# Self-attention heads: own PSUM bank for the row of maxima, one exponential, a larger GpSimd share

## The diff under test

The PSUM tensors are laid out anew: the turned scores have one tensor of three banks, bank 7 is for the row of maxima alone, and bank 6 takes the outputs of every head (two banks by turns before). The row now waits for the copy of the row before, and the turned scores wait for the exponentials. The exponential is one instruction over 1280 columns without a bias; the shift that the bias gave is added to the maxima. The scaling of the maxima is two `tensor_tensor` operations with constant tiles in SBUF in place of one `tensor_scalar`. GpSimd takes the last 896 columns of the remainders and VectorE the first 384.

```diff
-        ln_p = sb("ln_p_s", [P, 1])
+        units = sb("units", [P, 2, QT])
...
-        bank = [ctx.enter_context(nc.psum_tensor(f"bank{i}", [P, 512], F32)) for i in range(8)]
+        low_banks = [ctx.enter_context(nc.psum_tensor(f"bank{i}", [P, 512], F32)) for i in range(3)]
+        turned_scores = ctx.enter_context(nc.psum_tensor("turned_scores", [P, 3, 512], F32))
+        high_banks = [ctx.enter_context(nc.psum_tensor(f"bank{i}", [P, 512], F32)) for i in (6, 7)]
+        bank = [b[:] for b in low_banks] + [turned_scores[:, i, :] for i in range(3)] + [b[:] for b in high_banks]
+        O_BANK, ROW_BANK = bank[6], bank[7]
+        shift = math.log(P_SCALE) * Q_SCALE * Q_SCALE * math.sqrt(DS) / M_UNIT
...
-        POOL_AT = P_COLS - 512
+        POOL_AT = P_COLS - 896
...
+                nc.gpsimd.memset(units[:, 0, :], -1.0 / M_UNIT).then_inc(units_set, 1)
+                nc.gpsimd.memset(units[:, 1, :], shift).then_inc(units_set, 1)
...
                     pe.wait_ge(m_ready, n + 1)
                     if n >= 1:
-                        pe.wait_ge(s_exp, n)
+                        pe.wait_ge(row_set, n)
                     for t in range(QT):
-                        i = add(bank[5][0:1, t * P:(t + 1) * P], m16[:, n, t:t + 1], keep.ident16[:], t == 0, True)
+                        i = add(ROW_BANK[0:1, t * P:(t + 1) * P], m16[:, n, t:t + 1], keep.ident16[:], t == 0, True)
                     i.then_inc(r_ready, 1)
 
                 def head_scores_turned(n):
                     pe.wait_ge(row_set, n + 1)
+                    if n >= 1:
+                        pe.wait_ge(s_exp, n)
...
-                    at = bank[6 + n % 2][:, 0:QT * (DS + 1)].rearrange("p (t n) -> p t n", n=DS + 1)
+                    at = O_BANK[:, 0:QT * (DS + 1)].rearrange("p (t n) -> p t n", n=DS + 1)
                     pe.wait_ge(s_low, n + 1)
                     pe.wait_ge(s_low_pool, n + 1)
-                    if n >= 2:
-                        pe.wait_ge(s_norm, n - 1)
+                    if n >= 1:
+                        pe.wait_ge(s_norm, n)
...
-                    nc.scalar.activation(QS[3 * DS:3 * DS + 1, n, :], bank[5][0:1, :], ACT.Copy,
-                                         scale=-1.0).then_inc(row_set, 1)
+                    nc.scalar.activation(QS[3 * DS:3 * DS + 1, n, :], ROW_BANK[0:1, :], ACT.Copy).then_inc(row_set, 1)
...
-                    for b in range(3):
-                        cols = slice(b * 512, min((b + 1) * 512, P_COLS))
-                        i = nc.scalar.activation(p32[:, n % 2, cols], bank[3 + b][:, 0:cols.stop - cols.start], ACT.Exp,
-                                                 bias=ln_p[:], scale=1.0 / (Q_SCALE * Q_SCALE * math.sqrt(DS)))
-                    i.then_inc(s_exp, 1)
+                    nc.scalar.activation(p32[:, n % 2, :], turned_scores[:].rearrange("p b n -> p (b n)")[:, 0:P_COLS],
+                                         ACT.Exp, scale=1.0 / (Q_SCALE * Q_SCALE * math.sqrt(DS))).then_inc(s_exp, 1)
...
-                    nc.vector.tensor_scalar(m16[:, n, :], mx[:, n, :], 1.0 / M_UNIT, None, ALU.mult).then_inc(m_ready, 1)
+                    nc.vector.tensor_tensor(mx[:, n, :], mx[:, n, :], units[:, 0, :], ALU.mult).then_inc(m_scaled, 1)
+                    dve.wait_ge(m_scaled, n + 1)
+                    nc.vector.tensor_tensor(m16[:, n, :], mx[:, n, :], units[:, 1, :], ALU.add).then_inc(m_ready, 1)
```

More of the change, by code:

```diff
@@ L818, in self_attention @@
                                                      sem("row_set"))
+        units_set, m_scaled = sem("units_set"), sem("m_scaled")
         st_ready, s_exp, s_high, s_low, s_low_pool = (sem("st_ready"), sem("s_exp"), sem("s_high"), sem("s_low"),
@@ L863, in _ @@
             def _(pool):
-                nc.gpsimd.memset(ln_p[:], math.log(P_SCALE)).then_inc(small_set, 1)
                 nc.gpsimd.memset(V[:, :, :, DS:DS + 1], KV_SCALE).then_inc(small_set, 1)
+                nc.gpsimd.memset(units[:, 0, :], -1.0 / M_UNIT).then_inc(units_set, 1)
+                nc.gpsimd.memset(units[:, 1, :], shift).then_inc(units_set, 1)
+                pool.wait_ge(units_set, 2)
+                pool.wait_ge(small_set, 1)
+                nc.gpsimd.memset(KS[3 * DS:3 * DS + 1], M_UNIT).then_inc(small_set, 1)
                 pool.wait_ge(small_set, 2)
-                nc.gpsimd.memset(KS[3 * DS:3 * DS + 1], M_UNIT).then_inc(small_set, 1)
-                pool.wait_ge(small_set, 3)
                 for n in range(HS):
@@ L977, in weigh @@
                     i.then_inc(av_ready, 1)
-                pe.wait_ge(small_set, 3)
+                pe.wait_ge(small_set, 2)
                 pe.wait_ge(masks_loaded, 32)
@@ L1034, in exps @@
                         act.wait_ge(s_low_pool, n - 1)
-                    for b in range(3):
-                        cols = slice(b * 512, min((b + 1) * 512, P_COLS))
-                        i = nc.scalar.activation(p32[:, n % 2, cols], bank[3 + b][:, 0:cols.stop - cols.start], ACT.Exp,
-                                                 bias=ln_p[:], scale=1.0 / (Q_SCALE * Q_SCALE * math.sqrt(DS)))
-                    i.then_inc(s_exp, 1)
-                act.wait_ge(small_set, 3)
+                    nc.scalar.activation(p32[:, n % 2, :], turned_scores[:].rearrange("p b n -> p (b n)")[:, 0:P_COLS],
+                                         ACT.Exp, scale=1.0 / (Q_SCALE * Q_SCALE * math.sqrt(DS))).then_inc(s_exp, 1)
+                act.wait_ge(small_set, 2)
                 row(0)
@@ L1120, in norm @@
                                             ALU.mult).then_inc(s_norm, 1)
+                dve.wait_ge(units_set, 2)
                 maxima(0)
```

## The computation

```python
def _L0_attn_ref(x, Wq, Wk, Wv, Wo):
    ...
    q = _rope_embed(q)
    k = _rope_embed(k)
    scores = jnp.einsum('bhqd,bhkd->bhqk', q, k) / jnp.sqrt(jnp.asarray(Dh, x.dtype))
    ...
    scores = scores + causal
    attn = jax.nn.softmax(scores, axis=-1)
    out = jnp.einsum('bhqk,bhkd->bhqd', attn, v)
    out = out.transpose(0, 2, 1, 3).reshape(B, S, Dm)
    return out @ Wo.T
...
    x = x + _L0_xattn_ref(_layernorm(x, axis=-1), ctx_768, ...)
    x = x + _L0_attn_ref(_layernorm(x, axis=-1), ...)
    x = x + _L0_ffn_ref(_layernorm(x, axis=-1), ...)
```

## Baseline

| | |
|---|---|
| time, median of 3 runs | 1960.54 us (1960.4 to 1960.92) |
| profiled execution | 1961.64 us, span 1959.5 us |
| mean granted TensorE clock | 0.981 |
| granted clock, 1744 to 1776 us | 1.00 |
| busy share: PE, DVE, ACT, POOL | 93%, 62%, 68%, 61% |
| copies of the row (L1027) start at | 1760.66, 1764.63, 1768.59 us |
| exponentials of one head (L1037) | 1.61 us |
| last head's values divided (L1118) | 1788.62 us |

### Its profile

One profiled execution on the slowest core, in us unless ns is written; L12 is line 12 of the kernel. 1 busy time (PEld: TensorE's weight loads), 2 busy tenths in 40 slices (PEclk: granted clock), 3 DMA queues, 4 the chain that ended last, 5 costly groups with the idle time before them and its releaser, 6 DMA issues. The chain is left out here.

```text
span 1959.5 us, 55999 instructions
## 1 busy us (share of the span) xinstructions
PE 1825.9 (93%) x23976; PEld 1306.4 (67%) x23976; DVE 1218.3 (62%) x1912; ACT 1327.1 (68%) x1676; POOL 1196.4 (61%) x603
## 2 busy tenths in 40 slices
PE   6879999999999999999999999999999988867798
PEld 3447777777777777777777777777777664355665
DVE  6986667666766676667666666666651123677752
ACT  5647776777677767776777777777778860677653
POOL 4537776777677767776677767777789980022112
PEclk9989999999999999999999999999999999988899
DMA  7300000000000000000000000000002100153223
GB/s 228 111 5 2 6 6 2 2 6 6 2 2 6 6 2 6 6 2 2 6 6 2 2 6 2 2 2 2 2 3 87 63 3 22 28 188 137 55 34 55
DMA packets 35457, 54.63 MB, mean 28 GB/s; under 512 B 3072, under 2 KB 19072, under 8 KB 35216
## 3 DMA queue, kind: packets, MB, share of 16 engines
q1 hardware_dynamic: 32528, 46.08, 7.1%
q0 software_dynamic: 2688, 4.98, 1.9%
HBM read 43.97 MB, written 6.03 MB: 26 GB/s over the span
## 5 line engine op out<-in xcount | busy, mean ns | idle before, releaser
L322 POOL TENSOR_TENSOR pl<-p,ph 128x1024 f16<-128x1024 f32 x512 | 1083.5, 2137 | 407.4 <-ACT ph L566 407.1
L638 DVE TENSOR_REDUCE cmx<-slot 128x2 f32<-128x1024 f32 x512 | 623.7, 1224 | 254.9 <-PE slot L370 254.5
L559 ACT ACTIVATE p<-slot 128x1024 f32<-128x1024 f32 x512 | 496.3, 1021 | 251.0 <-PE slot L386 250.9
L566 ACT ACTIVATE ph<-p 128x1024 f16<-128x1024 f32 x512 | 510.8, 1049 | 0.0
L411 PE MATMUL pv<-vt,ph 128*128 128x129 f16 x3072 | 387.7, 221 | 6.3 <-POOL pl L322 3.6
L413 PE MATMUL pv<-vt,pl 128*128 128x65 f16 x3072 | 371.0, 193 | 0.0
L411 PEld LDWEIGHTS pv<-vt,ph 128*128 128x128 f16 x3072 | 277.1, 97 | 112.1 <-issue 88.8
L359 PE MATMUL slot<-w_hl,store 128*128 128x128 f16 x4608 | 299.0, 219 | 0.3 <-ACT p L559 0.3
L359 PEld LDWEIGHTS slot<-w_hl,store 128*128 128x128 f16 x4608 | 276.3, 98 | 5.7 <-ACT p L559 0.8
L413 PEld LDWEIGHTS pv<-vt,pl 128*128 128x128 f16 x3072 | 279.0, 98 | 0.0
L347 PE MATMUL slot<-store,w_hl 128*128 128x256 f16 x1980 | 251.9, 272 | 0.3
(11 more groups left out here) (235 smaller groups left out, 2099.1 us busy)
## 6 DMA issues: line engine op xcount, KB each, us to landing
store<-in_ctxT SPq DMA_DIRECT2D x32, 384.0 KB, 3.6
store<-in_L_ffn_w_in SPq DMA_DIRECT2D x8, 1024.0 KB, 10.6
store<-in_L_ffn_w_out SPq DMA_DIRECT2D x8, 1024.0 KB, 12.8
store<-in_L_xattn_Wo SPq DMA_DIRECT2D x1, 2048.0 KB, 10.0
store<-in_L_xattn_Wq SPq DMA_DIRECT2D x2, 896.0 KB, 10.0
w_raw<-in_wk_pairs SPq DMA_DIRECT2D x8, 192.0 KB, 2.4
w_raw<-in_wv_pairs SPq DMA_DIRECT2D x8, 192.0 KB, 2.3
p<-in_x SPq DMA_DIRECT2D x4, 256.0 KB, 3.4
```

The costliest lines, as they stand in the source:

```text
L322: nc.gpsimd.tensor_tensor(PL[:, k % P_RING], p32[:, k % P32_RING], ph[:, k % P_RING], ALU.subtract).then_inc(pl_ready, 1)
L559: nc.scalar.activation(p32[:, k % P32_RING], W[:].rearrange("p h n -> p (h n)"), ACT.Exp, scale=EXP_SCALE).then_inc(exp_done, 1)
L566: nc.scalar.activation(ph[:, k % P_RING], p32[:, k % P32_RING], ACT.Copy).then_inc(ph_ready, 1)
L638: nc.vector.tensor_reduce(cmx[:, p % 2, :, 2 * (b % 2) + unit % 2, b // 2], W[:], X_AXIS, ALU.max).then_inc(m_red, 1)
```

## Timing with the edit

About level: a run takes 0.2% more time than it did.

| | before | after |
|---|---|---|
| time, median of 20 runs | 1960.53 us | 1964.24 us |
| range | 1958.84 to 1965.15 | 1962.57 to 1966.92 |
| profiled span | 1959.5 us | 1961.7 us |
| mean granted TensorE clock | 0.981 | 0.980 |

The ratio is 1.002, with a 95% interval of 1.0013 to 1.0026: the change makes the kernel slower by 3.7 us (0.2%).

What follows compares the result with a forecast made beforehand. The prediction took each head to be bound by GpSimd's subtraction, the held scaling and the row: 4.6 us, 0.6 more than before. Over some 14 heads +8.4 us, less about 1 given back, led to 1968 us, range 1953.5 to 1975.

Steps and rivals of the forecast that it cites:

- a tensor_tensor does not escape: VectorE's scaling of the maxima: two SBUF inputs still end with GpSimd's subtraction, as 192 columns did, taking 2.29 us.
- a head takes 1.9 + 0.3 + 2.4 = 4.6 us: Loop of one head: GpSimd's subtraction, two scalings with handover, then row start to GpSimd's start; 0.6 us more than before.
- over some 14 heads +8.4 us: Heads run one after another: 0.6 us more each over some 14 of the 16 adds 8.4 us.
- the first and last heads give back about 1: First and last heads of the 16: they return about 1 us of the added time.
- The way to the other side: Scaling of the maxima: short tensor_tensors not held by GpSimd, 3.5 us a head, about 1954 us; chance of over 0.2% faster 0.24.
- The three terms named (1.31 + 1.68 + 0.4): VectorE's loop in a head: row start to maxima, maxima, free scaling; about 3.5 us a head.

## Afterwards

### Why the prediction was right, and where its size was off

The prediction said slower, 1968 us in a range of 1953.5 to 1975; the kernel measured 1964.24 us, 3.7 us slower where 7.5 were forecast. The mechanism and the length of a head were right; two terms of the sum, the number of longer heads and what the first heads give back, were not.

- **The main cause.** The changed kernel is slower because VectorE's tiny scaling of the maxima cannot run while GpSimd subtracts, GpSimd's subtraction was made longer (1.15 to 1.88 us), and the loop that is left once the row no longer waits for the exponentials goes through that scaling: 4.53 us a head in place of 3.96. With the constants of the scaling put in PSUM, and GpSimd's 896 columns kept, the scalings took 0.16 us each, where the first had taken 1.03 us on average (1744 to 1776 us), and the kernel took 1953.26 us: 11 us less than the changed kernel and 7 less than before.
- **The Trainium skill on this.** By its page "SBUF — State Buffer", section "SBUF: two separate sides", VectorE and GpSimd share a pair of ports as an exclusive lock. VectorE needs the pair in a 2-port mode, or with two SBUF inputs against a GpSimd operation that reads SBUF; whichever engine starts first has it for its whole instruction, and the other blocks. By that rule the four-column operation waits for a 1.88 us subtraction to end, and the trace agrees: 1.25 us, ending 0.02 us behind GpSimd.
- **The step "a tensor_tensor does not escape".** The prediction took from one instruction of the cross-attention (192 columns, 2.29 us, where the median of the 16 on its line was 0.35) that an operation with two SBUF inputs is held as well. It holds for four columns: 0.16 us before GpSimd's first subtraction, up to 1.35 us beside one. One `tensor_scalar` for the two `tensor_tensor` gave 1961.06 us and was held in the same way (1.25 us). The Trainium skill, page "VectorE: DVE Perf Modes", section "The perf-mode tier table", has `tensor_scalar` on fp32 in SBUF in a doubled mode, and its section "Why PSUM operands drop a tier" says that the 2×_2P mode needs both SBUF read ports; by that rule this form is held too, and the run agrees.
- **The step "a head takes 1.9 + 0.3 + 2.4 = 4.6 us"** (GpSimd's subtraction, then the end of the scaling and its handover, then row, copy and cast to GpSimd's next start). It is right to a tenth, and so is each term: 1.88 + 0.27 + 2.38 = 4.53 us in nine of the twelve middle heads. The other three took 4.73: there the granted clock was 0.50, the lower of TensorE's two levels (1.2 and 2.4 GHz), from 1752 to 1762 and from 1776 to 1783 us. In the two heads ahead of either fall TensorE had stood idle 1.72 us before the row. At the lower level the four row matmuls took 0.58 us in place of 0.38, so those three heads cost 0.2 us each, which the prediction had left out; a third fall (1738.6 to 1742 us) lay between two rows and lengthened no head.
- **The step "over some 14 heads +8.4 us" was too large.** The longer loop had its price from head 3 to head 15, twelve intervals, and that was 7.4 us (54.98 against 47.54): 14 was the wrong number of heads, 0.6 us each was right.
- **The step "the first and last heads give back about 1" was the larger miss.** The first three intervals gave back 2.8 us, the last head 0.06. Before, the three took 4.75, 5.49 and 5.30 us, as exponentials, row, scores and turned scores followed one upon another, and the granted clock was 0.50 from 1717 to 1731 us. After, with the row overlapping the exponentials, they took 3.61, 4.60 and 4.53; the clock was 0.50 from 1715 to 1721 and from 1725 to 1728 us. The shorter time at half speed is not what gives the gain: with GpSimd's share put back to 512 columns in the changed kernel the clock was 0.50 from 1716 to 1729 us, and the three took 12.15 us, against 15.54 before and 12.74 after.
- **The way to the other side** (short tensor_tensors not held, 3.5 us a head, about 1954 us) did not occur. With the hold taken off the scaling the kernel did take 1953.26 us and 3.56 us a head, but that it comes so near is in part luck. The three terms named (1.31 + 1.68 + 0.4) make 3.4 us, and they are the loop of row, scores, maxima and scaling; the 3.56 us were set by VectorE's whole work, which never stood idle before its maxima there, because its subtraction of 384 columns was now held in place of the scaling.
- **What the larger share was worth.** Put back to 512 columns in the changed kernel it gave 1955.66 us. So the rest of the change gains 4.8 us, the larger share costs 8.6 on top of it, and the two together make the 3.7 us measured, to 0.1. In the trace of that run the gain is 3.4 us in the first three intervals and 1.7 us in the next twelve (3.80 us a head for most). The larger share alone in the kernel before gave 1970.62 us, 10.2 us slower. How much of the gain is the row's own bank and how much the single exponential was not tested apart.

The stretches outside the heads, whose code is the same, are 2.4 us shorter in the profiled execution after. That lies within what executions differ by: in the traces of the six kernels the first row copy starts between 1714.82 and 1717.39 us, and 169.3 to 171.6 us follow the last division. With the larger share alone in the kernel before, where everything ahead of the heads is unchanged, the first copy started at 1715.77 in place of 1717.39 us.

What stays open: the profiled execution after was one of the quicker ones (1963.47 us, mean granted clock 0.980), and the other 19 of that kernel had 0.974 to 0.977. The kernel before had 0.980 to 0.984 in 22 executions. So in most executions after TensorE was at half speed for longer than the trace shows, and where it was is not known.

### What to carry to other kernels

Moving columns from VectorE to GpSimd is not free when VectorE carries the short steps of a loop. Here 384 more columns on GpSimd cost 8.6 us, mostly because a step of 0.16 us stood still until GpSimd's 1.88 us were over, where it had been 1.15 us. The sign of it in a timeline is a short instruction that lasts several times as long as its twin (1.25 against 0.16 us) and ends with another engine's. Before shifting work about, try such a step with one operand in PSUM, in columns that TensorE does not write at that time: here this took 11 us off the changed kernel.

### What the runs showed of the hardware that was not expected

- The hold moves on rather than vanishing. With the scaling free, the subtraction of 384 columns behind it was held, 1.38 us for 0.55, and VectorE became what sets the head. A head still fell from 4.53 to 3.56 us, as the row no longer waits for GpSimd to end: GpSimd's idle time between two subtractions fell from 2.65 us to 1.55 and 1.80 by turns.
- Which engine is held went by who started first. In the middle heads GpSimd starts first and takes its plain 1.88 us. In the last two heads, where both wait for the same cast, VectorE started 0.04 us ahead (1786.09 against 1786.13), and GpSimd's instruction lasted 2.25 us. In the kernel before VectorE's 768 columns (0.96 us) started 0.05 us ahead there, and GpSimd's 512 columns took 1.93 us in place of 1.15. After:

```profile
1786.09 0.56 DVE L1137 TENSOR_TENSOR pl_s<-p_s,ph_s 128x384 f16<-128x384 f32 x1 [1.50 <-ACT ph_s L1056]
...
1786.13 2.25 POOL L881 TENSOR_TENSOR pl_s<-p_s,ph_s 128x896 f16<-128x896 f32 x1 [2.65 <-ACT ph_s L1056]
```

- TensorE's clock fell where its waits were longest, and the fall lengthened the loop again. In the middle heads (1731 to 1773 us) the granted clock stayed at 1.00 in the three kernels in which TensorE stood idle at most 1.16 us before a row: the kernel before, the changed one with 512 columns, and the changed one with the constants in PSUM. It fell to 0.50 in stretches in the three in which TensorE stood idle 1.72, 1.54 or 1.53 us before some rows: the changed kernel, the same with one `tensor_scalar`, and the kernel before with the larger share. That these waits are what brings it down is an inference from this comparison; no run changed them alone. With the larger share alone in the kernel before, the granted clock from 1744 to 1776 us was 0.71 to 0.78 where it had been 1.00, the scores took up to 3.07 us for 1.74, and the kernel lost 10.2 us where 5 were expected from the hold.
